# Causal row maxima: the mask is added on VectorE in the instruction that takes the maximum

## The diff under test

For units of one head whose keys end at the diagonal, TensorE leaves out the triangle, and VectorE uses one `tensor_tensor_reduce`: it adds a mask from SBUF to the bank, writes the sum back into the bank, and gives the maximum of each row. The mask `causal` grows from 128 to 512 columns, zeros ahead of the triangle. In each batch entry and for each of the 4 key heads these are the 16 units of query tiles 2, 3, 6 and 7: 256 in all, half of 384 columns and half of 512. Units of two or four heads keep the triangle and the plain reduction.

```diff
+LOWEST = -3.4028234663852886e38
+
+def masked_on_vector(unit):
+    qt, heads, k0, kn = unit
+    return len(heads) == 1 and k0 + kn == (qt + 1) * P
...
-        causal = sb("causal", [P, P], BF16)
+        causal = sb("causal", [P, CH], BF16)
...
-            nc.gpsimd.affine_select(out=causal[:, :], in_=causal[:, :], compare_op=ALU.is_ge, fill=NEG, base=0,
-                                    pattern=[[-1, P]], channel_multiplier=1)
+            nc.gpsimd.affine_select(out=causal[:, :], in_=causal[:, :], compare_op=ALU.is_ge, fill=NEG,
+                                    base=CH - P, pattern=[[-1, CH]], channel_multiplier=1)
...
-                        last = nc.vector.reduce_max(
-                            dst, ps_spare[:, bank_of(s), 0:nj * kn].rearrange("p (j n) -> p j n", j=nj), AX_X)
+                        if masked_on_vector(units[c][u]):
+                            o = ps_spare[:, bank_of(s), 0:kn]
+                            last = nc.vector.tensor_tensor_reduce(o, o, causal[:, CH - kn:CH], 1.0, LOWEST,
+                                                                  ALU.add, ALU.max, dst)
+                        else:
+                            last = nc.vector.reduce_max(
+                                dst, ps_spare[:, bank_of(s), 0:nj * kn].rearrange("p (j n) -> p j n", j=nj), AX_X)
...
-                            diag = k0 + kn == (qt + 1) * P
+                            diag = k0 + kn == (qt + 1) * P and not masked_on_vector(units[c][u])
...
-                                ins = nc.tensor.matmul(o[:, kn - P:kn], identb[:, :], causal[:, :], start=False,
+                                ins = nc.tensor.matmul(o[:, kn - P:kn], identb[:, :], causal[:, CH - P:CH], start=False,
```

## What the kernel has to compute

```python
q, k = rope(h @ w_q), rope(h @ w_k)          # 16 query heads, 4 key heads, 16 wide
logits = einsum('bqhd,bkhd->bhqk', q, repeat(k, 4)) * 16 ** -0.5
logits = where(tril(ones(L, L)), logits, -inf)
attn = softmax(logits, axis=-1)
ao = einsum('bhqk,bkhd->bqhd', attn, v)
```

## Baseline

| | |
|---|---|
| time, median of 3 runs | 1202.29 us (1201.63 to 1205.46) |
| profiled execution, its span | 1198.38 us, 1196.7 us |
| busy: PE, DVE, ACT, POOL | 1068.8, 845.0, 582.9, 342.5 us |
| chain that ended last, by engine | PE 66%, DVE 20%, ACT 4%, issue 4%, SPq 3%, DMA 2% |
| its maxima (DVE, L1038) | mxa 6%, mxb 2% |
| its triangles (PE, L1339) | 2% |

### One profiled run, no edit

How to read it: one execution, slowest core, us unless ns; L and a number is a source line. 1 busy time by engine, 2 the same in 40 slices (tenths; PEclk the granted TensorE clock), 3 DMA queues, 4 the chain that set the end, 5 groups by cost and what they waited for, 6 DMA issues and landing times.

```text
span 1196.7 us, 18872 instructions
## 1 busy us (share of the span) xinstructions
PE 1068.8 (89%) x6848; PEld 645.8 (54%) x6880; DVE 845.0 (71%) x1908; ACT 582.9 (49%) x905; POOL 342.5 (29%) x568
## 2 busy tenths in 40 slices
PE   1588998999988999999998999999999899989997
PEld 1555343368875434337886533335887543433786
DVE  7678888555677888835767888855577688884565
ACT  4452655643353565563335366565335345657342
POOL 5232311122442221123434231212254223112242
PEclk9999999999999999999999999999999999999999
DMA  7174000000129000000025500000011900000002
GB/s 202 56 88 47 1 2 2 18 19 1 60 62 119 2 2 2 2 19 18 18 88 71 64 2 1 2 18 19 1 54 57 123 8 2 2 1 19 19 18 71
DMA packets 49918, 41.31 MB, mean 35 GB/s; under 512 B 9824, under 2 KB 49312, under 8 KB 49824
## 3 DMA queue, kind: packets, MB, share of 16 engines
q1 hardware_dynamic: 49824, 40.08, 18.4%
HBM read 19.74 MB, written 4.19 MB: 20 GB/s over the span
## 4 chain that ended last, share of the span: by engine, by line
PE 66%; DVE 20%; ACT 4%; issue 4%; SPq 3%; DMA 2%; POOL 1%; DVEq 0%; ACTq 0%
PE ps_main L1273 19%; PE ps_acc L1273 11%; PE ps_spare L1335 10%; PE ps_acc L1533 9%; PE ps_main L1507 7%; DVE mxa L1038 6%; PE ps_spare L1273 3%; ACT pexp L874 2%; DVE sgf L1093 2%; DMA qs<-qkT 2%; PE ps_spare L1339 2%; DVE mxb L1038 2%; PE ps_spare L1357 1%; SPq L574 1%; SPq L576 1%
## 5 line engine op out<-in xcount | busy, mean ns | idle before, releaser
L874 ACT ACTIVATE pexp<-ps_main 128x1024 f32<-128x1024 f32 (+3 forms) x384 | 293.0, 809 | 190.9 <-PE ps_main L1507 188.6
L1038 DVE TENSOR_REDUCE mxa<-ps_spare 128x1 f32<-128x512 f32 (+3 forms) x432 | 271.7, 665 | 62.0 <-PE ps_spare L1339 34.6
L1335 PE MATMUL ps_spare<-ks,qs 96*128 96x512 bf16 (+3 forms) x768 | 226.1, 333 | 49.2 <-DVE mxa L1038 33.4
L720 POOL TENSOR_SCALAR_AFFINE_SELECT pexp<-pexp 128x256 f32<-128x256 f32 x256 | 103.5, 409 | 422.0 <-ACT pexp L874 419.7
L1335 PEld LDWEIGHTS ps_spare<-ks,qs 96*128 96x128 bf16 x768 | 73.3, 97 | 228.8 <-DVE mxa L1038 120.3
L1507 PE MATMUL ps_main<-qs,ks 99*128 99x512 bf16 (+3 forms) x768 | 175.5, 327 | 4.2 <-ACT pexp L874 4.0
L1533 PE MATMUL ps_acc<-pexp,vt 128*32 128x512 f32 (+3 forms) x1536 | 164.0, 499 | 0.7 <-POOL pexp L720 0.7
L728 POOL TENSOR_TENSOR gu_lo<-sgm,gu_hi 128x512 fp32r<-128x512 f32 x64 | 82.9, 1296 | 203.7 <-ACT gu_hi L893 203.7
L1038 DVE TENSOR_REDUCE mxb<-ps_spare 128x1 f32<-128x384 f32 (+3 forms) x176 | 109.2, 639 | 28.6 <-PE ps_spare L1339 25.9
L893 ACT ACTIVATE gu_hi<-sgm 128x512 fp32r<-128x512 f32 x64 | 40.4, 632 | 165.8 <-DVE sgm L1254 165.8
L710 POOL TENSOR_TENSOR hd_lo<-sgf,hd_hi 128x512 fp32r<-128x512 f32 x48 | 61.3, 1277 | 138.0 <-ACT hd_hi L826 138.0
(11 more groups left out here) (217 smaller groups left out, 2043.0 us busy)
## 6 DMA issues: line engine op xcount, KB each, us to landing
xr<-in_L_attn_x_dram SPq DMA_DIRECT2D x100, 128.0 KB, 2.1
qs<-qkT SPq DMA_DIRECT2D x96, 128.0 KB, 7.8
out_dram<-x SPq DMA_DIRECT2D x16, 256.0 KB, 2.3
ks<-qkT SPq DMA_DIRECT2D x48, 64.0 KB, 6.5
stage_w<-in_L_attn_w_dram SPq DMA_DIRECT2D x4, 512.0 KB, 6.2
stage_w<-in_L_attn_w_dram SPq DMA_DIRECT2D x1, 1024.0 KB, 5.8
stage_w<-in_L_ffn_gate_w_dram SPq DMA_DIRECT2D x1, 704.0 KB, 7.5
stage_w<-in_L_ffn_up_w_dram SPq DMA_DIRECT2D x1, 704.0 KB, 8.9
```

The lines of the kernel that those rows point to most:

```text
L720: nc.gpsimd.affine_select(out=v, in_=v, compare_op=ALU.is_ge, fill=0.0, base=0, pattern=[[0, 2], [1, P]], channel_multiplier=-1)\
L874: nc.scalar.activation(pexp[:, n % 4, :, 0:w], ps_main[:, 2 * pr:2 * pr + 2, 0:w], ACT.Exp, scale=SCALE).then_inc(exp_done.sem, 1)
L1038: last = nc.vector.reduce_max(dst, ps_spare[:, bank_of(s), 0:nj * kn].rearrange("p (j n) -> p j n", j=nj), AX_X)
L1335: ins = nc.tensor.matmul(o, qs[0:SROWS, c, g * GH + j, (qt - c * CT) * P:(qt - c * CT + 1) * P], ks[0:SROWS, g, k0:k0 + kn], start=True, s ...
```

## On the chip

Faster: a run takes 0.69% less time than it did.

The kernel with the change takes 1194.68 us (1193.77 to 1195.47, four runs) against 1202.44 us (1201.63 to 1205.46, four runs): a ratio of 0.9931, 95% interval 0.9911 to 0.995. It is 7.8 us faster; 1206 us was forecast, 4 us slower.

What follows compares the result with a forecast made beforehand. TensorE and VectorE were taken to bound the kernel in turn where the change acts. About -9 us for TensorE and +13 us for VectorE gave +4 us, so 1206 us, range 1192 to 1222.

Steps and rivals of the forecast that it cites:

- TensorE's term: TensorE, maxima: removing 256 triangles at 0.06 us saves at most 15 us, of which 9 to 10 us should show.
- VectorE's term: VectorE, maxima: new instruction 0.14 us longer in 256 units, 36 us; 9 us on the chain, 13 us with banks held longer.
- The way to the other side: VectorE, maxima: new instruction about 690 ns, like the plain reduction; only TensorE's gain left, 1192 us; faster by over 0.3%: 0.28.

## Review

### Why the prediction was wrong

The forecast was 1206 us, from -9 us for TensorE and +13 us for VectorE. The kernel with the change took 1194.68 us, the one before 1202.44 us: inside the stated range of 1192 to 1222 us, but faster where slower was forecast. The main cause is that TensorE no longer issues 256 triangle matmuls, and that the VectorE instruction which took their place costs less than half of what was assumed: without the triangles and with the plain maximum the kernel took 1189.99 us against 1201.88 us (ratio 0.9892), and with the triangles kept and the new instruction added 1207.05 us (ratio 1.005). About half of the gain comes from shorter work and the rest goes with TensorE's clock, as shown below.

**TensorE's term, 256 slots of 0.06 us with two thirds on the path, -9 to -10 us: right.** The kernel works four batch entries one after the other; an entry is measured here from its first feed-forward step to its last exponential. With the triangles left out and the plain maximum kept, an entry in which the clock did not fall became 2.2 us shorter (189.9 instead of 192.1 us), four of them 8.8 us. Only part of the 15 us came through; one reason that the traces show is that TensorE then waits more for banks. The waits of TensorE, in total us, times, and longest, first before, then without triangles, then with the change:

```profile
PE ps_spare L1335 <- DVE mxa L1038: 32.2, 68, 2.9
...
PE ps_spare L1335 <- DVE mxb L1038: 4.0, 15, 0.3
```

```profile
PE ps_spare L1344 <- DVE mxa L1047: 35.9, 76, 2.9
...
PE ps_spare L1344 <- DVE mxb L1047: 4.3, 16, 0.3
```

```profile
PE ps_spare L1349 <- DVE mxa L1052: 26.7, 53, 2.8
...
PE ps_spare L1349 <- DVE mxa L1049: 11.8, 40, 0.4
...
PE ps_spare L1349 <- DVE mxb L1052: 3.5, 12, 0.3
...
PE ps_spare L1349 <- DVE mxb L1049: 2.1, 10, 0.3
```

They are 36.2 us in the first (36.7 and 37.3 us in the other two traces of the kernel before), 40.2 us in the second and 44.1 us with the change. So some 3 to 4 us of the 15 us taken from TensorE turned into waits for VectorE, and another 4 us of waits came with the new instruction. Where the rest of the 15 us went was not traced.

**VectorE's term, 0.14 us for each of 256 units, +13 us: this is the step that failed, by its size.** The second operand, the write-back and the handing out of the maximum were put at 0.14 us of VectorE's time a unit, 36 us in all; a quarter of it was taken to be on the path, 9 us, and that was raised to 13 us because banks are held longer. In the trace the read of the accumulator that hands out the maximum (142 ns) overlaps the next instruction, and VectorE's busy time grew by 9.2 us, 36 ns a unit. What is left is the bank: it comes free, for example, 0.75 us after the start of a unit instead of 0.68 us, on the mean of the 256 units 0.08 us later, at most 256 x 0.08 = 20 us. With the new instruction added and the triangles kept, a batch entry grew by 0.8 us, 3.2 us a run, a sixth of these 20 us, and the timed runs by 5.2 us. TensorE's waits for these banks were 39.8 us in that trace, about 3 us more than before, which is what the entries grew by: the later release is the cost. So the 13 us were two and a half to four times too high, above all because 36 us of VectorE's time were assumed and 9.2 us measured. The Trainium skill, page "VectorE: DVE Perf Modes", section "Two Vector instructions with no wait between them", says that an operation which also writes out its accumulator is two instructions, the operation and an accumulator read. The trace agrees: 256 of each, the read 142 ns.

**The start was left out of the sum.** The mask is four times as wide, and the first of the feed-forward steps starts 0.9 us later: on the mean of four traces with the wide mask 52.4 us after the beginning of the span, against 51.4 us in three of the kernel before. Of this 0.6 us goes with the mask: two stretches of VectorE's work on the chain, beside GpSimd's setting up of the constants, take 2.38 and 2.57 to 2.58 us in all four traces, against 2.10 and 2.25 to 2.27 us in all three. The other 0.3 us is the landing of the first transfer on the chain, which took 3.1 to 4.1 us from trace to trace.

**The clock was left out of the sum.** TensorE's granted clock falls now and then from 1.00 to 0.50 for a stretch of 3.4 us. With the change a batch entry in which it did not fall became 1.3 us shorter (190.8 instead of 192.1 us), four of them 5.2 us. With the mask's 0.6 us at the start that makes -5.2 + 0.6 = -4.6 us, while a second set of runs measured 8.2 us less (1193.69 against 1201.88 us). The rest, about 4 us, goes with the clock by all that the runs show: the two kernels with all triangles ran at a median granted clock of 0.989 and 0.990, the two without the 256 at 0.996 and 0.997, whichever instruction VectorE used. A difference of 0.007 is 0.007 x 1200 / 0.5 = 17 us less at half clock, five stretches of 3.4 us. One of them, within the exponentials, made 30.0 us of 28.5 us; ten of them, in three traces of the kernel before, cost 10 us together. So five fewer are worth an estimated 5 us, about the remainder. With the triangles left out and the plain maximum the remainder is the same (-11.9 against -8.8 + 0.6), and with triangles and mask it is small (+5.2 against +3.2 + 0.6). At like clocks (one run at 0.992 against two at 0.993) the kernel without triangles took 7.5 to 9.6 us less than before, not 11.9. Still the clock's share is a remainder and an estimate, not a price measured by itself: in a single run time and clock go together only loosely, since the place of a fall counts. Why the clock falls less often without the triangles stays open. The Trainium skill, page "TensorE: Matmul & The Clock Gate", section "A second HAM failure mode: psum-queue depth-cycling", describes a kernel whose matmuls cycle through PSUM banks, and in which short idle times of TensorE between groups of matmuls make the clock swing between its levels. If the same decided here, the change should have lowered the clock, since it made TensorE wait more for banks; here the clock rose (0.989 to 0.996) while the waits rose (36.2 to 44.1 us), so these waits alone do not explain it.

**The way to the other side was close to the truth.** It was said that an instruction which streams as fast as the plain reduction and hands out its maximum in passing would give 1192 us. The new instruction streams 15 to 29 ns slower, and the maximum is handed out in passing as far as VectorE's time goes, though not for the bank. That the 1194.68 us lie so near is in part chance: the 10 us there were TensorE's term alone, without the clock, and the runs have about 4 us of the clock in them and the bank's cost against it.

### What to carry to other kernels

An instruction that leaves a second one behind it on the same engine has two prices: the time it takes of the engine, read from the growth of busy time and the distance between starts, and the time until its buffer comes free, read from its start to the end of the second one. Price each by what waits for it, and do not add durations of rows that may overlap. And where the difference looked for is under one per cent, compare stretches in which the granted clock did not fall, and look at the clock of all runs before putting a difference down to the stretches.

### What the runs showed of the hardware that was not expected

- The read of the accumulator (142 ns) runs beside other VectorE work: of 256 reads, 104 start together with the next instruction to 0.01 us, and in 168 cases the next instruction starts before the read ends. The instruction that streams, adds, writes the row back to PSUM and takes the maximum took 713 ns for 512 columns, against 684 ns for the plain maximum that writes nothing back.
- In three traces of the kernel before, the parts behind the start that no fall of the clock touched repeat to 0.1 us; what differs is the start and the falls. One fall cost between nothing and 2.3 us, about 1 us on the mean of ten.
- The mean granted clock of a run went with the triangles (medians 0.989 and 0.990 with all 512, 0.996 and 0.997 with 256; single runs overlap), although TensorE was idle for longer without them (137.8 us of the span with the change, 127.9 us before).
